# Results of the second experts scattered to token order by indirect DMA, and loaded back contiguously

**Trace summary.** The page is one execution under the profiler, slowest core; times in us unless marked ns, Lnnn a source line. Parts: engine busy times, 40 slices in busy tenths (PEclk is TensorE's granted clock), DMA queues, the critical chain, the costliest instruction groups (busy, mean ns, idle before and its releaser), DMA issues. The chain is left out here.

```text
span 2340.5 us, 59993 instructions
## 1 busy us (share of the span) xinstructions
PE 1702.8 (73%) x21646; PEld 1279.0 (55%) x21647; DVE 1160.5 (50%) x3147; ACT 950.8 (41%) x2226; POOL 1089.3 (47%) x1438
## 2 busy tenths in 40 slices
PE   6999993947878778773676776677774279997770
PEld 4777761446767667671444554455452157775550
DVE  5777777923444344342455555555578012322332
ACT  3666663623333333331334433443464034542330
POOL 4677761055444444427344445444410734335536
PEclk9999995968887887885778877888795589998885
DMA  4111110012222222242211111111100212232222
GB/s 165 43 40 38 37 31 11 1 44 73 70 69 68 70 72 70 66 66 56 102 42 38 36 34 40 37 34 37 36 19 3 54 48 59 61 57 63 73 68 72
DMA packets 146837, 123.00 MB, mean 53 GB/s; under 512 B 27403, under 2 KB 132011, under 8 KB 145963
## 3 DMA queue, kind: packets, MB, share of 16 engines
q0 software_dynamic: 26112, 55.30, 10.4%
q1 hardware_dynamic: 120382, 65.58, 9.3%
q10 hardware_dynamic: 240, 0.70, 0.1%
HBM read 80.28 MB, written 41.23 MB: 52 GB/s over the span
## 5 line engine op out<-in xcount | busy, mean ns | idle before, releaser
L1425 POOL DMA_INDIRECT arena<-expert_rows,token_of_slot x432 | 409.6, 948 | 571.2 <-issue 220.8
L1527 PE MATMUL bank<-arena 128*128 128x128 f32 x1152 | 272.5, 364 | 54.1 <-issue 53.8
L413 POOL DMA_INDIRECT arena<-slot_results,slot x256 | 247.2, 966 | 119.7 <-issue 86.8
L1527 PEld LDWEIGHTS bank<-arena 128*128 128x128 f32 x1152 | 227.2, 241 | 84.0 <-issue 68.5
L893 PE MATMUL bank<-arena,Vp 128*32 128x64 f32 x4096 | 154.6, 239 | 133.0 <-issue 133.0
L1808 DVE TENSOR_TENSOR arena<-bank,arena 128x352 f32<-128x352 f32 x144 | 75.5, 524 | 340.0 <-ACT arena L1787 235.9
L1741 PE MATMUL bank<-W,arena 128*128 x576 | 210.6, 491 | 13.6 <-issue 11.2
L893 PEld LDWEIGHTS bank<-arena,Vp 128*32 128x32 f32 x4096 | 100.2, 118 | 192.7 <-issue 192.6
L1618 DVE TENSOR_SCALAR arena<-bank 128x256 f32<-128x256 f32 x144 | 60.9, 423 | 267.2 <-remote 230.0
L610 DVE RECIPROCAL arena<-bank 128x256 f32<-128x256 f32 x64 | 112.1, 1752 | 156.8 <-PE bank L899 156.8
L1755 PEld LDWEIGHTS bank<-W,arena 128*128 128x128 f32 (+1 forms) x864 | 120.4, 200 | 126.4 <-issue 120.1
(11 more groups left out here) (195 smaller groups left out, 3749.5 us busy)
## 6 DMA issues: line engine op xcount, KB each, us to landing
slot_results<-arena SPq DMA_DIRECT2D x108, 256.0 KB
arena<-in_ctx SPq DMA_DIRECT2D x64, 128.0 KB
expert_rows<-arena SPq DMA_DIRECT2D x64, 128.0 KB
arena<-expert_rows,token_of_slot POOLq DMA_INDIRECT x432
arena<-slot_results,slot POOLq DMA_INDIRECT x384
X<-in_x SPq DMA_DIRECT2D x32, 128.0 KB, 2.1
W<-in_w SPq DMA_DIRECT2D x4, 1024.0 KB
out_x<-arena SPq DMA_DIRECT2D x32, 128.0 KB
```

What stands on the lines that cost most here:

```text
L413: nc.gpsimd.indirect_dma_start(out=gb[i.par][:, to:to + D], out_offset=None, in_=ys, in_offset=bass.IndirectOffsetOnAxis(ap=slot[:, at, k: ...
L1425: nc.gpsimd.indirect_dma_start(out=XE[n % R][:, c * ROW:(c + 1) * ROW], out_offset=None, in_=ts, in_offset=bass.IndirectOffsetOnAxis(ap=to ...
L1527: last = nc.tensor.matmul(h, Wc[i.par][:, c * 2 * F0 + u * F0:c * 2 * F0 + (u + 1) * F0], XT[i.par][:, c * P:(c + 1) * P], start=False, st ...
```

**Old kernel.**

- measured time: 2348.83 us
- profiled execution, its own time: 2341.94 us
- its span: 2340.5 us
- mean granted clock of TensorE: 0.832 of full speed
- PE busy: 1702.8 us (73%)
- POOL busy: 1089.3 us (47%)
- gathers of tokens' rows by POOL (both expert stages): 432
- gathers of the second experts' results by POOL: 128, 121.5 us busy

**Task.**

```python
def _L1_ffn_ref(x, gate_w, w1, w3, w2):
    ...
    scores = jax.nn.softmax(xf @ gate_w.T, axis=-1)
    expert_weights, expert_indices = jax.lax.top_k(scores, K)
    expert_weights = expert_weights / jnp.sum(expert_weights, axis=-1, keepdims=True)
    x_rep = jnp.repeat(xf, K, axis=0)
    ...
    for e in range(E):
        m = (flat_idx == e)[:, None]
        xe = jnp.where(m, x_rep, 0.0)
        h = jax.nn.silu(xe @ w1[e].T) * (xe @ w3[e].T)
        out = h @ w2[e].T
        y = y + jnp.where(m, out, 0.0)
    y = jnp.sum(y.reshape(T, K, -1) * expert_weights[..., None], axis=1)
    return y.reshape(orig_shape)
...
x = x + _L1_ffn_ref(_layernorm(x, axis=-1), ...)
```

**Change tried.** Each result tile is written by an indirect DMA of GpSimd to the row of its token and choice, instead of by SyncE in slot order; unused slots go to spare rows. GpSimd issues four gathers and four such writes in turn for each group, with the gathers four groups ahead. Two DRAM tensors hold the results of early (52 token tiles, 28 groups) and late tokens. SyncE loads the results of a pair of token tiles with one contiguous DMA of 256 KB; VectorE adds one pair in each of the last 26 tiles, and the last 6 pairs after them. There are four buffers of results and of sums, and six of loaded results. The late experts' slots are moved to begin at a fixed tile, and the inverse map of slots also yields the row of each slot, with some more VectorE operations.

```diff
@@ -46,11 +46,15 @@
 
 
 SLOT_TILES = [TOKENS * K0 // P + E0, TOKENS * K1 // P + 2 * E1]
-EARLY = 44
-EARLY_GROUPS = (EARLY * K1 + E1) // GROUP
-ADDS_FROM = EARLY_GROUPS + 1
+EARLY = 52
+EARLY_TILES = EARLY * K1 + E1
+EARLY_GROUPS = EARLY_TILES // GROUP
+FIRST_ADD = EARLY_TILES + 6
 WIDE_RING = 12
-SUM_RING = 4
+SUM_RING = 6
+AHEAD = 4
+LOADS_AHEAD = 5
+assert TILES - EARLY <= 2 * SUM_RING
 RING = 4
 STORE_LAG = 6
 LIMIT = 7.0
...
@@ -1109,6 +1114,9 @@
                                    allow_small_or_imprecise_dtypes=True).then_inc(slot_iota, 1)
                     nc.gpsimd.iota(ids, pattern=[[P, TILES // 4]], base=1, channel_multiplier=1,
                                    allow_small_or_imprecise_dtypes=True).then_inc(slot_iota, 1)
+                    if layer:
+                        nc.gpsimd.iota(unused, pattern=[[P, NT]], base=2 * EARLY * P + 2, channel_multiplier=1,
+                                       allow_small_or_imprecise_dtypes=True).then_inc(slot_iota, 1)
                 @block.vector
                 def _(dve):
                     def link(ins):
...
@@ -1162,6 +1170,11 @@
                     link(nc.vector.tensor_tensor_scan(pad_end, ones_f[:].broadcast_to([P, E]), padded, 0.0,
                                                       ALU.mult, ALU.add))
 
+                    if layer:
+                        late_by = my_end
+                        link(nc.vector.tensor_scalar(late_by, pad_end[:, E1 - 1:E1], -1.0, float(EARLY_TILES * P),
+                                                     ALU.mult, ALU.add))
+                        link(nc.vector.tensor_scalar(pad_end[:, E1:E], pad_end[:, E1:E], late_by, None, ALU.add))
                     link(nc.vector.tensor_tensor(shift, pad_end, padded, ALU.subtract))
                     link(nc.vector.tensor_tensor(shift, shift, ends, ALU.subtract))
                     link(nc.vector.tensor_tensor(shift, shift, count, ALU.add))
...
@@ -1291,6 +1305,28 @@
                     nc.vector.tensor_copy(low, low_i).then_inc(split, 1)
                     dve.wait_ge(split, 2 * layer + 2)
 
+                    def link(ins):
+                        chained[0] += 1
+                        ins.then_inc(chain, 1)
+                        dve.wait_ge(chain, chained[0])
+
+                    def add_quarter(g):
+
+                        dve.wait_ge(summed, base + (g + 1) * QUARTER // 2)
+                        of = [bank[4 * k + g][:, 0:NT] for k in range(K1)]
+                        if g == 0:
+                            nc.vector.tensor_scalar(second, of[1], 1.0, None, ALU.min)
+                            link(nc.vector.tensor_copy(found, of[0]))
+                            link(nc.vector.tensor_tensor(found, found, of[1], ALU.add))
+                        else:
+                            nc.vector.scalar_tensor_tensor(second, of[1], 1.0, second, ALU.min, ALU.add)
+                            link(nc.vector.tensor_copy(in_quarter, of[0]))
+                            link(nc.vector.tensor_tensor(in_quarter, in_quarter, of[1], ALU.add))
+                            link(nc.vector.tensor_scalar(offset, in_quarter, 1.0, float(g * QUARTER * P),
+                                                         ALU.min, ALU.mult))
+                            link(nc.vector.tensor_tensor(in_quarter, in_quarter, offset, ALU.add))
+                            link(nc.vector.tensor_tensor(found, found, in_quarter, ALU.add))
+
                     for n in range(PAIRS):
                         c = n % 3
                         if n >= 3:
...
@@ -1303,12 +1339,19 @@
                                 .broadcast_to([P, 2, w, K]),
                                 ik(part)[:, 2 * n:2 * n + 2, :].unsqueeze(2).broadcast_to([P, 2, w, K]),
                                 ALU.is_equal).then_inc(done, 1)
-
-                    def link(ins):
-                        chained[0] += 1
-                        ins.then_inc(chain, 1)
-                        dve.wait_ge(chain, chained[0])
-
+                        if layer and n > QUARTER // 2 and n % (QUARTER // 2) == 1:
+                            add_quarter(n // (QUARTER // 2) - 1)
+                    if layer:
+                        add_quarter(3)
+                        nc.vector.tensor_scalar(token_of_slot[:, 0:NT], found, -1.0, 0.0, ALU.add, ALU.max)
+                        parts = ((0, slice(0, EARLY_TILES)), (1, slice(EARLY_TILES, NT)))
+                        link(nc.vector.scalar_tensor_tensor(offset, found, 0.5, unused, ALU.is_lt, ALU.mult))
+                        link(nc.vector.scalar_tensor_tensor(offset, found, 2.0, offset, ALU.mult, ALU.add))
+                        link(nc.vector.tensor_tensor(offset, offset, second, ALU.add))
+                        for h, at in parts:
+                            nc.vector.tensor_scalar(row_of_slot[:, at], offset[:, at], float(-2 - h * 2 * EARLY * P),
+                                                    None, ALU.add)
+                        return
                     for g in range(4):
                         dve.wait_ge(summed, base + (g + 1) * QUARTER // 2)
                         if g == 0:
...
@@ -1348,12 +1391,13 @@
                         pe.wait_ge(scaled, n + base + 1)
                         for j in range(2):
                             for k in range(K):
+                                of_k = k if layer else 0
                                 last = nc.tensor.matmul(
-                                    total[g][:, 0:NT],
+                                    bank[4 * of_k + g][:, 0:NT],
                                     by_id[c].rearrange("p (i k s) -> p i k s", i=2, k=K)[:, j, k, :],
                                     hot_high[c].rearrange("p (i s k) -> p i s k", i=2, k=K)[:, j, :, k],
-                                    start=in_g == 0 and j == 0 and k == 0,
-                                    stop=in_g == QUARTER // 2 - 1 and j == 1 and k == K - 1)
+                                    start=in_g == 0 and j == 0 and (layer == 1 or k == 0),
+                                    stop=in_g == QUARTER // 2 - 1 and j == 1 and (layer == 1 or k == K - 1))
                         last.then_inc(summed, 1)
 
 
...
@@ -1367,28 +1411,26 @@
         final_in = [sem(f"final_in{q}") for q in range(SUM_RING)]
         wide_in = [sem(f"wide_in{q}") for q in range(WIDE_RING)]
         final_sum = sem("final_sum")
-        stored = [sem(f"stored{q}") for q in range(2)]
+        scattered = [sem(f"scattered{q}") for q in range(4)]
+        rows_early = yt[0][0:2 * EARLY * P, :].rearrange("(i p k) d -> p i (k d)", p=P, k=K1)
+        rows_late = yt[1][0:2 * (TILES - EARLY) * P, :].rearrange("(i p k) d -> p i (k d)", p=P, k=K1)
+        stored = [sem(f"stored{q}") for q in range(4)]
         out_rows = out.rearrange("b s d -> (b s) d").rearrange("(i p) d -> p i d", p=P)
 
-        def final_gather(pool, n, gb):
+        def final_load(sp, n, gb):
             q = n % SUM_RING
             if n >= SUM_RING:
 
-                hold(pool, final_sum, (n - SUM_RING + 1) * K1)
-            for j in range(2):
-                for k in range(K1):
-                    at = (j * K1 + k) * D
-                    nc.gpsimd.indirect_dma_start(
-                        out=gb[q][:, at:at + D], out_offset=None, in_=ys,
-                        in_offset=bass.IndirectOffsetOnAxis(ap=slot[:, 2 * n + j, k:k + 1], axis=0),
-                    ).then_inc(final_in[q], 16)
+                sp.wait_ge(final_sum, (n - SUM_RING + 1) * K1)
+            rows = rows_early[:, 2 * n:2 * n + 2, :] if n < EARLY // 2 else rows_late[:, 2 * n - EARLY:2 * n - EARLY + 2, :]
+            sp.dma_start(gb[q].rearrange("p (i f) -> p i f", i=2), rows).then_inc(final_in[q], 16)
 
         def final_add(dve, n, gb, res):
-            q, r = n % SUM_RING, n % 2
-            dve.wait_ge(final_in[q], (n // SUM_RING + 1) * 16 * 2 * K1)
-            if n >= 2:
-
-                dve.wait_ge(stored[r], n // 2 * 16)
+            q, r = n % SUM_RING, n % 4
+            dve.wait_ge(final_in[q], (n // SUM_RING + 1) * 16)
+            if n >= 4:
+
+                dve.wait_ge(stored[r], n // 4 * 16)
             dve.nop(nofuse=True)
             for k in range(K1):
                 for j in range(2):
...
@@ -1405,7 +1447,7 @@
         def final_store(sp, n, res):
             sp.wait_ge(final_sum, (n + 1) * K1)
             sp.dma_start(out_rows[:, 2 * n:2 * n + 2, :],
-                         res[n % 2].rearrange("p (i d) -> p i d", i=2)).then_inc(stored[n % 2], 16)
+                         res[n % 4].rearrange("p (i d) -> p i d", i=2)).then_inc(stored[n % 4], 16)
 
         def group_loop(eng, lo, hi, body):
 
...
@@ -1641,49 +1683,56 @@
             base = SLOT_TILES[0] // GROUP
             place[0] = 0
             XE = [carve(GROUP * ROW) for _ in range(WIDE_RING)]
-            XT, YE = (carve2(GROUP * D) for _ in range(2))
+            XT = carve2(GROUP * D)
```

(102 more changed lines are left out.)

**Outcome.** Run time stayed within half a per cent, up by 0.33%.

The changed kernel takes 2353.6 us (median of 29 runs, 2341.5 to 2366.1), beside 2345.84 us for the kernel before in the same comparison (29 runs). The ratio is 1.0033, with a 95% interval of 1.0021 to 1.0045: a third of a per cent slower, where some 90 us less had been forecast and a slower time had been given one chance in twenty. The profiled execution has a span of 2358.9 us.

The account below looks back on a forecast made before the run. GpSimd was to bound the second experts: 1886.3 us plus about 348 for 272 operations gives 2234, the end makes 2251, the map's 4 a span of 2255, a time near 2263; predicted 2257 us, range 2222 to 2296.

Parts of the forecast that it names:

- The step that failed: Second experts: GpSimd becomes the limit all through, eight indirect DMAs for a group costing 10.0 us against TensorE's 9.2 us.
- The price: Second experts: each indirect DMA, gather or write, costs GpSimd 1.25 us, so eight for a group cost 10.0 us.
- The sum: Second experts: from 1886.3 us, 16 gathers done, 272 operations follow in 340 us, with holds about 348, to 2234.
- the forecast span of 2255: Whole kernel: 2251 us at the end of the store plus 4 for the longer inverse map, some 85 below 2340.5.
- the fall from 612 to 391 matmuls in 100 us: Second experts, after about 2100 us: TensorE's matmuls drop while VectorE waits for gathered results between its work.
- The wait at the opening: Start of second experts: TensorE's 32.9 us wait; if 48 gathers in a row caused it, up to 33 us more go; one in three.
- The end: After GpSimd's last operation: landing of 2 us, six loads with their sums 12, and a store of 3.
- The longer inverse map: The longer inverse map of slots adds 4 us to the span.
- The strongest way to a slower time: Second experts: writes cost GpSimd 2 us, VectorE's adds stall behind late loads; 108 us eat the gain, about 2360 us.

**Why the prediction was wrong.**

**The main cause.** While GpSimd issues a long run of indirect DMAs back to back, TensorE's signals reach the other engines late, often only when the run is over. Runs of four (4.7 us) with 4.5 us idle between them held nothing back in the kernel before. In runs of eight ScalarE's long waits for TensorE mostly began 5 to 9 us after the run's start. The change joined four gathers and four writes into a run of eight, 9.9 us long, in nearly every group. A group of four tiles then took 14.2 us instead of 9.2. This is shown from both sides. The kernel before, made to gather in runs of eight and changed in nothing else, became 45 us slower (ratio 1.0191). The changed kernel with a break of 1.6 us after every four indirect DMAs became 44 us faster (2309 beside 2354 us; 41 by the ratios to the kernel before), though GpSimd had more to do. With only the writes or only the gathers left on GpSimd, in fours, TensorE ran at about 600 matmuls in 100 us, as before the change, instead of 402. Part of the loss is the clock: the waits leave TensorE idle, and its mean granted clock over 100 us in mid-stage (2000 to 2100) fell from 1.00 to 0.90 of the full 2.4 GHz. Right after one wait, from 1939 to 1944 us, it was 0.50, which is 1.2 GHz, and four matmuls took 2.55 us there instead of 1.35.

**The step that failed** is that GpSimd would become the limit, at 10.0 us for a group of four tiles. The price was right: a write was issued every 1.28 us and a gather every 1.25, and eight took 9.9 us. The conclusion was not. The sum took the two engines as independent and the larger of 10.0 and 9.2 us as the pace. In fact TensorE was held for some 3 us within GpSimd's run, and GpSimd then idled for 4 us until the results came: neither was the limit, and they slowed each other in turn. At 14.2 - 10.0 = 4.2 us for each of the 31 runs of eight this is 130 us, more than the 90 us that had been forecast as gain. The earlier opening (below) gave some 29 us of it back: at 1890.3 us (1886.3 and 4 for the map), where the sum had 16 indirect DMAs issued, there were 39, and 23 x 1.25 = 29. The rest, 101 us, is nearly all of the 104 us between the forecast span of 2255 and the profiled 2358.9.

**The evidence was in the profile before, and was read wrongly.** The prediction put the fall from 612 to 391 matmuls in 100 us, late in the stage, down to VectorE waiting for gathered results. In that part the final gathers went in runs of eight, and ScalarE had 45 us of waits there (2100 to 2260 us) that no finished instruction ended; the runs followed each other 14.2 us apart, from 2139.5 to 2252.9 in eight steps. VectorE didn't wait for gathered results at all in that part: its 43.5 us of such waits all came after 2285 us. And with the final gathers replaced by plain loads of SyncE and the writes taken off GpSimd, TensorE ran 609 matmuls from 2100 to 2200 us, although VectorE's sums began at 2166. The slowed pace was the pace that the change spread over the whole stage. Earlier in the stage, with runs of four, TensorE was busy for all of 100 us (2000 to 2100).

**The wait at the opening** had been given one chance in three of being due to the 48 gathers in a row. It was. In the kernel before ScalarE resumed at 1885.4, 0.7 us after a run of 56 had ended; after the change the opening run is 20 long (the prediction had reckoned with 16, but the gathers of the fifth group are issued before the first writes) and ends at 1848.4, and ScalarE resumes at 1849.3. Without the scattered writes the run of 56 and the wait were back, and with no gathers there was none. Counted from the first gather ScalarE resumes after 25.7 us instead of 70.5, so this part of the gain came, and was lost again in the groups.

**The end** was right: 17 us had been reckoned from GpSimd's last write (2 for landing, 12 for loads and sums, 3 for the store), and 14.8 were measured. **The longer inverse map** was put at 4 us. The first gather came 8.7 us later in the profiled execution (1823.6 beside 1814.9), but not all of this is the map: GpSimd's wait before that gather grew from 48.3 to 53.9 us, which is 5.6, and the first gather came at 1818.8 us in a kernel with the old map and at 1819.0 and 1825.3 in two with the new one.

**The balance** of the two profiled executions: the gathers begin 8.7 us later; from there to the last copy of results it takes 514.3 us instead of 466.0, which is 48.3 more; from that copy to the end 21.0 instead of 59.6, which is 38.5 less. Together 18.5 us, the difference of the spans (2358.9 and 2340.5) to within rounding; the medians differ by 7.8.

**The strongest way to a slower time** had the right sign for another reason: writes at 2 us each and late loads. The writes cost 1.28 us, and VectorE waited 9.8 us for loads in all of the stage, all at the end. That the 2360 us named for this case lie near the measured 2353.6 is luck.

**Not VectorE.** The Trainium skill, "SBUF — State Buffer", in "SBUF: two separate sides", says that some VectorE operations lock GpSimd out of writing descriptors. That rule would show as a longer spacing of indirect DMAs; in the second experts of the changed kernel the 251 spacings within a run have a median of 1.28 us and, but for one of 1.43, none over 1.36, so it plays no part in the loss.

**What stays open** is what inside the chip is held. The starts of TensorE's instructions go on a little into the wait, its signals do not arrive, and a break of 0.95 us is too short while 1.6 us is enough at four DMAs in between. No length of a run can be named as the limit: in the opening run of the kernel before ScalarE still followed TensorE 15 us after the first gather (1830.3), and the first long wait began there, where in runs of eight it began after 5 to 9 us. Whether the time, the number of DMAs or what TensorE does meanwhile decides wasn't tried, and neither was whether the signal or the matmul itself is late.

**What to carry to other kernels.**

Before two kinds of work are put on one engine, look in the trace at what the other engines do while that engine works without a break, and not only at its busy share. Here indirect DMAs of GpSimd were free in fours with idle time between them, and cost TensorE a third of its pace in eights; a plain DMA of SyncE in place of one of the two kinds was worth over 100 us (2246 and 2193 us beside 2354, one run each), in kernels that leave out the order of the results or the choice of the tokens and so compute something else. Where waits end at or near the moment at which a third engine's run ends, and no instruction that is waited for ended then, suspect that run, and test it by making runs longer in the kernel that is fast.

**What the runs showed of the hardware.**

- ScalarE's long waits in runs of eight mostly began 5 to 9 us after the run's start, in the kernel before, in the changed one and in the one with gathers of eight; in a run of 56, ScalarE took single steps at 1839.9, 1849.7, 1860.2 and 1885.4.
- The Trainium skill, "Perfetto Trace Analysis", in "DMA Instruction — SWDGE (GPSIMD)", says that the profiled end of such an instruction is the end of making descriptors, not of moving data. The trace agrees: in the changed kernel the gather that started at 1933.45 and shows 0.99 us has its first packets at 1935.13. So the 9.9 us of a run is GpSimd making descriptors, with the DMA engines mostly idle (DMA share 0.14 to 0.17 over 100 us).
- An indirect write of 128 rows of 512 bytes costs GpSimd 983 ns and a gather of 128 rows of 544 bytes 952 ns.
